# Four-layer mixer on one core: last LSTM chunk combined in parts of two steps, down-weight low halves and slot numbers computed in pieces

## What was changed

The last chunk's 12 steps are divided into parts of 2, 2, 2, 2 and 4 steps in place of 2, 2, 4 and 4, so there are 12 parts in place of 11. In `step_t` a part of two steps is combined, both halves, at the head of the step two ahead of it; a part of four has its first half combined three steps ahead and its second two ahead. Gathers from the fifth part of a chunk on wait until the part four before has been combined. The low halves of the down weights, computed before the tile loop on VectorE, are computed one third at a time at the head of slots 0, 1 and 2, and TensorE waits for them ahead of the first `down0` and no longer ahead of the first `up0`. The computation of the last chunk's slot numbers and tile experts, `give(2)`, is split: the slot numbers stay in slot 4, the tile experts move to slot 5.

```diff
--- before.py
+++ after.py
@@ -41,8 +41,8 @@
 NSLOT = 4 * len(GROUPS)
 FIRST_TILE = [n for n, (c, t, g, j) in enumerate(TILES) if j == 0]
 CHUNK_TILE = [sum(NT[:c]) for c in range(CHUNKS + 1)]
-PARTS = [(c, STEP0[c] + at, n) for c in range(CHUNKS)
-         for at, n in [(0, 2), (2, 2)] + [(at, 4) for at in range(4, STEPS_OF[c], 4)]]
+SPLIT = [[2, 2, 4], [2, 2, 4, 4], [2, 2, 2, 2, 4]]
+PARTS = [(c, STEP0[c] + sum(SPLIT[c][:k]), n) for c in range(CHUNKS) for k, n in enumerate(SPLIT[c])]
 PART_OF = [p for p, (c, s0, n) in enumerate(PARTS) for _ in range(n)]
 SLOT_OF = {}
 for _c in range(1, CHUNKS):
@@ -606,7 +606,6 @@
 
             turn_rows_in(0)
             pe.wait_ge(wu_lo_done, E)
-            pe.wait_ge(wd_lo_done, 3)
             pe.wait_ge(tids_done, 2)
             for n in range(SLOTS):
                 if n < NTT:
@@ -626,6 +625,8 @@
                     pe.wait_ge(tids_done, CHUNKS)
                 if n + 1 in STEP_AT:
                     lstm_inputs(STEP_AT[n + 1])
+                if n == 2:
+                    pe.wait_ge(wd_lo_done, 3)
                 if 2 <= n < NTT + 2:
                     down0(n - 2)
                 if n - 1 in STEP_AT:
@@ -1295,11 +1296,10 @@
                 dve.tensor_tensor(up_lo[:, e, :], up_raw[:, e, :], up_hi[:, e, :].bitcast(F32),
                                   ALU.subtract).then_inc(wu_lo_done, 1)
 
-            def low_down():
+            def low_down(c):
                 dve.wait_ge(wd_hi_done, 2)
-                for c in range(3):
-                    dve.tensor_tensor(down_at[0:CH0[c][1], :, c, 1, :], down_raw[0:CH0[c][1], :, c, 1, :],
-                                      down_at[0:CH0[c][1], :, c, 0, :].bitcast(F32), ALU.subtract).then_inc(wd_lo_done, 1)
+                dve.tensor_tensor(down_at[0:CH0[c][1], :, c, 1, :], down_raw[0:CH0[c][1], :, c, 1, :],
+                                  down_at[0:CH0[c][1], :, c, 0, :].bitcast(F32), ALU.subtract).then_inc(wd_lo_done, 1)
 
             def choose(n, part, first, second, top, runner, sel, place):
 
@@ -1367,7 +1367,7 @@
                 if c == CHUNKS - 1:
                     last.then_inc(centred, 1)
 
-            def give(c):
+            def give_rows(c):
 
                 n, at = STEPS_OF[c], slice(STEP0[c], STEP0[c] + STEPS_OF[c])
                 ceiled, through, base, before_at = (cnt[:, k, :] for k in (3, 4, 5, 6))
@@ -1376,6 +1376,10 @@
                 link(dve, dve.tensor_scalar(ceiled, COUNTS[c][:, 256 + E:256 + 2 * E], 1.0 / P, 0.5 - 0.5 / P, ALU.mult, ALU.add))
                 slots(n, NT[c], before_at, through, base, ceiled, slot0, pick0[:, :, at], place_of(c), cw[:, :, at],
                       idx[:, :, at]).then_inc(idx_done, 1)
+
+            def give_tiles(c):
+
+                through = cnt[:, 4, :]
                 experts(4 * ROWS4[c], through, tiles0[:, 0:256], tiles0[:, 256:288], WCOL,
                         tids[:, TID0[c]:TID0[c] + 4 * ROWS4[c]]).then_inc(tids_done, 1)
 
@@ -1389,7 +1393,8 @@
             summed(3)
             pick(0)
             gated(4)
-            give(0)
+            give_rows(0)
+            give_tiles(0)
             gated(5)
             summed(4)
             gated(6)
@@ -1400,11 +1405,11 @@
             pick(1)
             for e in range(4):
                 low_up(e)
-            give(1)
+            give_rows(1)
+            give_tiles(1)
             pick(2)
             for e in range(4, E):
                 low_up(e)
-            low_down()
 
             def add_h(k):
                 rows = tok[:, k * BS:(k + 1) * BS, :]
@@ -1505,8 +1510,12 @@
 
             low_rows(0)
             for n in range(SLOTS):
+                if n < 3:
+                    low_down(n)
                 if n == 4:
-                    give(2)
+                    give_rows(2)
+                if n == 5:
+                    give_tiles(2)
                 if n == 12:
                     weigh()
                 if n == 19:
@@ -1538,11 +1547,11 @@
             def step_t(s):
 
                 k = s - TAIL[0]
-                for ahead, halves in ((3, (0,)), (2, (1,))):
-                    if s + ahead in TAIL_PARTS and s + ahead > TAIL[0] + 2:
-                        combine(TAIL_PARTS[s + ahead], halves[0])
-                if s == TAIL[0]:
-                    combine(TAIL_PARTS[s + 2], 0)
+                if s + 3 in TAIL_PARTS and PARTS[TAIL_PARTS[s + 3]][2] == 4:
+                    combine(TAIL_PARTS[s + 3], 0)
+                if s + 2 in TAIL_PARTS:
+                    if PARTS[TAIL_PARTS[s + 2]][2] == 2:
+                        combine(TAIL_PARTS[s + 2], 0)
                     combine(TAIL_PARTS[s + 2], 1)
                 dve.wait_ge(gate_done, 4 * k + 1)
                 dve.scalar_tensor_tensor(out=uv[:, 1, :], in0=gact[:, 1, :], scalar=1.0, in1=cell_t[:],
@@ -1956,6 +1965,8 @@
                         pool.wait_ge(y_out[r], 16 * len(range(r, CHUNK_TILE[c + 1], 4)))
                     if c:
                         pool.wait_ge(x1_done, p)
+                elif p >= RING:
+                    pool.wait_ge(x1_done, p - RING + 1)
                 for s in range(s0, s0 + steps_in):
                     for k in range(2):
                         nc.gpsimd.indirect_dma_start(out=yg[:, k, s - STEP0[c], :], out_offset=None, in_=yrows[c],
```

## What the kernel has to compute

```python
# layer 0, experts (x is the input scaled by a gate, then added back)
xn = rms_norm(x, norm_scale)
scores = jnp.einsum('bsd,ed->bse', xn, w_router)
_, ids = jax.lax.top_k(scores, 2)
c = jnp.take_along_axis(jax.nn.softmax(scores, axis=-1), ids, axis=-1)
val, gate = jnp.split(jnp.einsum('bsd,ehd->bseh', xn, w_up), 2, axis=-1)
y = jnp.einsum('bseh,edh->bsed', val * jax.nn.silu(gate), w_down)
out = jnp.sum(jnp.take_along_axis(y, ids[..., None], axis=2) * c[..., None], axis=2) + x
# layer 1, LSTM over the steps
def step(carry, xw_t):
    prev_h, prev_c = carry
    a = xw_t + prev_h @ Wh
    i, f, o = (jax.nn.sigmoid(a[:, k * Hdim:(k + 1) * Hdim]) for k in range(3))
    g = jnp.tanh(a[:, 3 * Hdim:])
    next_c = f * prev_c + i * g
    next_h = o * jnp.tanh(next_c)
    return ((next_h, next_c), next_h)
...
x = x + ffn0(cond0(x));  x = x + ffn1(lstm(x));  x = x + ffn2(cond2(x));  x = x + ffn3(cond3(x))
```

## Baseline

| what | before |
|---|---|
| time, median of 3 runs | 838.1 us (834.88 to 839.11) |
| the profiled execution's own time | 834.41 us |
| its span | 832.6 us |
| busy: PE, DVE, ACT, POOL | 71%, 69%, 55%, 32% |
| mean granted TensorE clock | 0.872 |
| chain that ended last | PE 44%, DVE 23%, ACT 14%, issue 8%, POOL 7%, DMA 3% |

### Profiler output for the unedited kernel

How to read it: one execution, slowest core, us unless ns; L and a number is a source line. 1 busy time by engine, 2 the same in 40 slices (tenths; PEclk the granted TensorE clock), 3 DMA queues, 4 the chain that set the end, 5 groups by cost and what they waited for, 6 DMA issues and landing times.

```text
span 832.6 us, 12380 instructions
## 1 busy us (share of the span) xinstructions
PE 591.2 (71%) x3344; PEld 481.8 (58%) x3344; DVE 578.4 (69%) x1396; ACT 459.5 (55%) x998; POOL 264.7 (32%) x269
## 2 busy tenths in 40 slices
PE   6558999999999986759700006767663879999870
PEld 6448997779877765647500004545452668777650
DVE  6777876756676752676979894778844666677762
ACT  4635665456555531557789656776432446566540
POOL 0777744000730007200000000213277740077274
PEclk9999999999999999989955555987775889999995
DMA  9937633112321112000000005000012222245352
GB/s 336 357 95 276 201 85 85 31 44 52 101 74 33 26 39 67 23 0 1 0 0 0 0 0 151 1 0 1 13 55 89 86 83 80 71 122 155 98 139 61
DMA packets 67249, 65.21 MB, mean 78 GB/s; under 512 B 8306, under 2 KB 56946, under 8 KB 67188
## 3 DMA queue, kind: packets, MB, share of 16 engines
q1 hardware_dynamic: 58996, 47.52, 18.5%
q0 software_dynamic: 8192, 16.92, 7.3%
HBM read 31.34 MB, written 33.07 MB: 77 GB/s over the span
## 4 chain that ended last, share of the span: by engine, by line
PE 44%; DVE 23%; ACT 14%; issue 8%; POOL 7%; DMA 3%; POOLq 0%; DVEq 0%; SPq 0%; ACTq 0%
PE bank L581 4%; POOL xrows L1982 4%; PE bank L569 3%; PE bank L560 3%; ACT gate_s L1084 3%; PE bank L874 3%; ACT gate_s L1096 3%; PE bank L561 3%; PE bank L562 3%; PE bank L515 3%; PE bank L601 2%; PE bank L516 2%; PE bank L517 2%; POOL hrow L1961 2%; PE bank L852 1%
## 5 line engine op out<-in xcount | busy, mean ns | idle before, releaser
L1961 POOL DMA_INDIRECT hrow<-yrows,idx x64 | 60.5, 945 | 172.0 <-DMA yrows<-ysb 153.4
L1995 POOL DMA_INDIRECT hsrow<-yrows,idx x64 | 60.5, 945 | 86.3 <-DMA yrows<-ysb 67.4
L1949 POOL DMA_INDIRECT xrows<-hrow,idx x64 | 66.8, 1044 | 40.8 <-DVE idx L1336 21.6
L581 PE MATMUL bank<-wall,hT_hi 128*128 (+1 forms) x255 | 78.3, 341 | 0.5 <-DVE ysb L1461 0.5
L2001 POOL TENSOR_TENSOR wall<-wall_raw,wall 128x512 fp32r<-128x512 f32 x8 | 10.0, 1271 | 213.5 <-ACT wall L1169 213.5
L1982 POOL DMA_INDIRECT xrows<-hsrow,idx x64 | 61.8, 965 | 46.8 <-DVE idx L1336 27.6
L874 PE MATMUL bank<-wall,hT_hi 128*128 x170 | 60.7, 357 | 13.1 <-DVE hT_lo L1870 8.6
L1450 DVE SCALAR_TENSOR_TENSOR h<-bank,xg,silu 128x352 f32<-128x352 f32 x85 | 49.4, 581 | 23.8 <-PE bank L562 12.1
L689 PE MATMUL bank<-con,tiny 128*1 128x128 f32 x5 | 1.8, 352 | 86.5 <-DVE tiny L1604 86.5
L560 PE MATMUL bank<-wall,xg_hi 128*128 x170 | 59.9, 353 | 4.2 <-DVE xg_lo L1436 4.2
L991 ACT ACTIVATE silu<-bank,xg 128x352 f32<-128x352 f32 x85 | 47.3, 557 | 25.5 <-PE bank L562 25.4
(11 more groups left out here) (332 smaller groups left out, 1962.4 us busy)
## 6 DMA issues: line engine op xcount, KB each, us to landing
yrows<-ysb SPq DMA_DIRECT2D x170, 64.0 KB
xrows<-zeros SPq DMA_DIRECT2D x11, 792.0 KB, 9.1
xg<-xrows SPq DMA_DIRECT2D x19, 264.0 KB, 3.1
xg<-xrows SPq DMA_DIRECT2D x19, 256.0 KB, 2.9
wall_raw<-in_w_up SPq DMA_DIRECT2D x8, 352.0 KB, 10.7
tok<-in_x SPq DMA_DIRECT2D x4, 512.0 KB, 8.5
wall_raw<-in_w SPq DMA_DIRECT2D x2, 1024.0 KB, 6.9
out<-orow SPq DMA_DIRECT2D x8, 256.0 KB, 2.3
```

Source lines behind the costliest of these rows:

```text
L581: last = pe.matmul(y, hT_hi[0:rows, n % 2, at], weights(n, rows, DOWN0 + 2 * P * c, 2 * P), start=(c == 0), stop=(c == 2))
L1949: nc.gpsimd.indirect_dma_start(out=xrows[c], out_offset=bass.IndirectOffsetOnAxis(ap=idx[:, k, s:s + 1], axis=0), in_=hrow[:, s, :], in_of ...
L1961: nc.gpsimd.indirect_dma_start(out=yg[:, k, s - STEP0[c], :], out_offset=None, in_=yrows[c], in_offset=bass.IndirectOffsetOnAxis(ap=idx[:, ...
L1995: nc.gpsimd.indirect_dma_start(out=yg3[q % 4][:, k, j, :], out_offset=None, in_=yrows3[c], in_offset=bass.IndirectOffsetOnAxis(ap=idx[:, k ...
```

## Timing with the edit

The edit saved 0.81% of the run time.

The kernel after the change takes 830.52 us (827.88 to 831.14, 6 runs), the kernel before beside it 836.77 us (834.88 to 839.11, 6 runs): 6.25 us less by the medians, ratio 0.9919 with a 95% interval of 0.9904 to 0.9933. It is faster, by 0.8%. The profiled execution after the change is the shortest of its six.

A forecast was written before the change was run, and what follows sets the result against it. Tiles and LSTM steps following each other without slack were taken to set the end. Gains of 1.8 + 1.0 + 2.4 = 5.2 us were to bring 838.1 to 832.9 us, range 829.5 to 836.8.

The forecast's parts named there:

- the sum: Whole kernel: gains at the first tile, slots 4 and 5 and the tail, 5.2 us, from 838.1 to 832.9 us.
- the tail: Last chunk's LSTM steps: step 21's 4.87 us gather wait goes, step 25 waits for the last gather, 2.4 us gained.
- Faster: Whole kernel: faster by over 0.5%, given a chance of 0.68.
- the range: Whole kernel's time after the change: 829.5 to 836.8 us around 832.9 us.
- the second term: Slots 4 and 5: tile experts moved one slot on let TensorE continue earlier, VectorE's work unchanged, 1.0 us gained.
- the other two: First tile, net gain 1.8 us; last chunk's LSTM steps, 2.4 us left of a 4.87 us wait.
- The first tile: Tile loop's start: first rows split 2.4 us earlier, last third holds slot 2 up by 0.6 us, net 1.8 us.
- The split of the slot numbers: Slots 4 and 5: tile experts, 1.36 us ahead of tile 4's product, move one slot on, 1.0 us gained.
- What follows step 31 only shifts: Behind the last LSTM step: everything should only shift in time, with no gain or loss counted there.

## Looking back

### Why the direction was right, and which terms of the sum were not

**The main cause.** The change makes the kernel 6.25 us faster, and most of that is the front of the tile loop: VectorE's low halves no longer hold up the first tile, which starts 2.7 us earlier, and its computation of the last chunk's slot numbers and tile experts holds TensorE up for 1.47 us in place of 2.81, with no slow matmuls behind. With everything but the tail's part of the change (the tail being the last chunk's LSTM steps behind the tile loop) the kernel took 831.40 us against 836.62 us (ratio 0.9947), and its tile loop ended 5.88 us earlier. The two pieces of the front timed alone gave 1.6 us (the low halves of the down weights in slots 0 to 2, ratio 0.9981, interval 0.9964 to 0.9998) and 3.1 us (the last chunk's slot numbers and tile experts in two slots, ratio 0.9963, interval 0.9947 to 0.998), and the tail alone 1.6 us (ratio 0.9981, interval 0.9963 to 0.9999). Together 6.3 us, against 6.8 us for the whole change by its ratio: they add up within their intervals. The prediction said 1.8 + 1.0 + 2.4 = 5.2 us. Faster and the range were right, but the sum came near in part by luck: the second term was 3.1 us and not 1.0, and the other two came out smaller than forecast, though within intervals that hold the forecast.

**The first tile was right in mechanism.** The prediction let the first rows be split 2.4 us earlier, with the last third of the low halves holding slot 2 up by 0.6 us. The kernel after shows the split 2.72 us earlier and the hold-up as it was put, on TensorE ahead of the first down product:

```profile
57.66 0.38 PE L581 MATMUL bank<-wall,hT_hi 128*128 x1 [0.60 <-DVE wall L1301]
```

It did not last: tile 3's product comes 2.50 us earlier, the last chunk's slot numbers start 2.88 us earlier (61.15 against 64.03), and with the low halves alone the tile loop ends 2.70 us earlier. So in the traces the 0.6 us is not lost for good. Timed alone the piece is 1.6 us, with an interval from 0.2 to 3.0 that holds both the 1.8 us of the prediction and the 2.7 us of the trace.

**The split of the slot numbers was the step that failed.** The prediction moved the tile experts one slot on, out of the way of tile 4's product, and gave that 1.0 us, since VectorE has no less to do. Alone it made the kernel 3.1 us faster. In its trace the tile loop ends 2.64 us earlier, from two parts of about equal size. First, tile 4's product on VectorE starts 2.77 us behind the start of the slot numbers in place of 4.03 (64.03 to 68.06 in the kernel before), 1.26 us earlier. Second, the kernel before has a gap on TensorE here that the prediction had not read:

```profile
64.03 0.16 DVE L1375 COPY cnt<-bank 128x8 f32<-128x8 f32 x1
...
69.25 0.87 PE L569 MATMUL bank<-con,h 128*128 128x128 f32 x3 [2.81 <-DVE hT_lo L1456]
...
71.21 0.49 PE L560 MATMUL bank<-wall,xg_hi 128*128 x1
...
73.01 0.58 DVE L1450 SCALAR_TENSOR_TENSOR h<-bank,xg,silu 128x352 f32<-128x352 f32 x1 [0.97 <-PE bank L562]
```

After 2.81 us without work the matmuls of 352 columns start 0.29 us apart in place of 0.16, the granted clock is 0.57 of full speed over 69 to 73 us (so mostly at the level of 1.2 GHz and not 2.4 GHz), and tile 6's product (73.01) follows tile 4's by 4.95 us. With the computation in two pieces the gap is 1.55 us, the clock stays at 1.00 and the distance is 3.68 us: 1.27 us less. The Trainium skill, in TensorE: Matmul & The Clock Gate, Part 1, says that the throttled state is the default and activity is what releases it; the traces agree, with 0.57 behind the gap of 2.81 us and 1.00 where that gap was filled with products. That the clock and not VectorE's order makes this second half was tested by leaving the order of before and filling the gap with 16 products that nothing reads: the distance fell to 3.61 us and the tile loop ended 1.37 us earlier. The time of that kernel did not fall, though (ratio 1.0009, interval 0.9989 to 1.0029). So the clock's share is shown for the tile loop and not for the kernel's time. In that trace what took it back lies behind the loop, where the instructions are those of before: the LSTM steps there took 56.95 us against 56.16, and the later layers 462.4 us against 461.9. Whether the extra products caused that or it is spread between executions is open.

**In the tail the wait moved as forecast, and its size was too large in the traces.** The prediction said that the wait for a gather at step 21 goes, that the gathers are no faster, that step 25 must then wait for the last one, and that 2.4 us remain. The wait did move, from 4.87 us at step 21 to 5.03 us at step 25, and the last gather was ready to be combined 2.50 us after its issue (334.65 to 337.15), as the 2.53 us read off before. Counted from the end of the tile loop the last part is combined at 31.80 us in place of 33.66, 1.86 us earlier and not 2.4: the last gather is issued 29.30 us behind the loop's end in place of 28.72, as six gathers kept GpSimd busy for 0.99 to 1.07 us in place of 0.94. Why they did is open. But from there to the end of step 31 it takes 24.31 us in place of 22.50, so in this pair of traces the tail as a whole gains 0.05 us (56.16 to 56.11). The three rows below are steps 26, 27 and 29 with the gate inputs behind it, in the kernel after. A row gives a stretch, its length, the busy time of TensorE, its weight load, VectorE, ScalarE and GpSimd, then the granted clock, the DMA share and GB/s:

```profile
339.80:343.70 3.90, 3.78 (x14) 3.06 (x14) 2.23 (x9) 2.03 (x6) 0.00 (x0) 0.50 0.00 0
343.70:347.10 3.40, 3.38 (x22) 3.16 (x22) 1.76 (x5) 2.27 (x7) 0.00 (x0) 0.83 0.02 5
...
351.30:354.90 3.60, 3.59 (x18) 3.59 (x19) 3.12 (x7) 1.67 (x5) 0.00 (x0) 0.55 0.00 0
```

TensorE had stood idle 5.31 us ahead of the first. Steps 26, 27 and 30 take 3.85, 3.47 and 3.68 us, 2.18 us more in all than the 2.95, 2.94 and 2.93 before. The kernel before pays a like price at another place, with step 22 behind its own wait:

```profile
335.00:338.50 3.50, 3.43 (x14) 2.71 (x14) 2.10 (x8) 2.04 (x6) 2.59 (x4) 0.56 0.24 56
```

One pair of traces is thin here. The five kernels traced with the old parts needed 56.16, 56.82, 57.34, 57.13 and 56.95 us from the end of the tile loop to the end of step 31, mean 56.9; the two with the new parts and nothing else in the tail needed 56.11 and 55.35, mean 55.7. That is 1.2 us, close to the 1.6 us timed with the tail's part alone. The best readings of the term are therefore 1.2 to 1.6 us and not 2.4, but the times alone do not exclude 2.4: the interval of the tail alone is 0.1 to 3.1 us, and the whole change less the change without its tail gives 1.0 us by the medians and 2.3 us by the ratios. What the prediction left out is that a wait moved along a chain takes its slow matmuls with it. Step 26 takes 3.85 us at a clock of 0.50 behind the wait, and in the five kernels with the old parts, which combine the same part of four steps there, 2.93 to 2.95 us at 1.00. Step 27 takes 3.47 us at 0.83, and 2.94 us at 1.00 in a kernel with the whole change and TensorE kept busy in the wait of step 25. Both name the clock as the cause, though VectorE's wait was only 1.81 us in that trace, so that it does not show what the filling does in a wait of 5 us. The 0.75 us of step 30 cannot be booked to the change: behind a like wait of 2.2 to 2.5 us, step 29 ran at a clock of 0.55 to 0.69 in four of the eight kernels traced, two of them with the old parts, and at 1.00 in the other four, and step 30 took 3.67 to 3.69 us in the first four and 2.93 to 2.94 in the others.

**"What follows step 31 only shifts" was right within the spread.** From the first reciprocal behind the LSTM (at 370.75 us before, 364.95 after) to the end of the span it takes 461.9 us before and 461.2 after. The other six kernels, whose instructions there are the same, took 460.7 to 466.8 us. The 0.7 us belong to that spread.

### What to carry to other kernels

When work is moved off the head of a chain, read what each idle time ahead of TensorE is followed by: a gap of 2.8 us here cost another 1.3 us in slow matmuls, so cutting it paid twice within the loop. When a wait is taken away, follow the queue that fed it to its last item: 24 gathers at 1.25 us each set the pace, and parting them more finely moved a wait of 4.9 us to a later step and left, by the best readings, 1.2 to 1.6 us. Time the pieces alone before the gain is booked to one of them, as a sum near the measured one can stand on a term that is off by 2 us.

### What the runs showed of the hardware

- A GpSimd gather of 128 rows of 512 bytes is issued every 1.25 us, now and then 1.3 to 1.4 us. Where VectorE stood waiting for the last gather of a later part (the sixteenth or the twenty-fourth of the last chunk), it could combine 2.50 to 2.62 us after that gather's issue started, in all eight traces. The eighth gather of the last chunk took 4.33 us in the kernel before (319.63 to 323.96) and 2.50 us in the kernel after (314.19 to 316.69), with the same gathers ahead of it. In the eight traces it took 4.06 to 4.55 us four times and 2.49 to 2.60 us four times, the tail's part of the change being there in either group, and step 20 ended 15.5 to 16.0 us behind the tile loop in the first and 14.0 to 14.2 in the second. The cause was not looked for; the wait for a later gather hides the difference. The Trainium skill, in DMA: Bandwidth & Descriptors, Anatomy of one DMA, gives a fit for DMAs issued from GpSimd that for 64 KB would come to an estimate of 2.15 us; the shorter durations here are 0.35 us above it.
- Layers 1 to 3, with the same instructions, took from 460.7 to 466.8 us in eight executions. The longest, with TensorE kept busy in step 25, had a granted clock of 0.70 over 146 us of them against 0.74 to 0.77 in the others. Whether more TensorE work ahead of a stretch lowers the clock within it was not settled; a gain of 1 us in one stage is not seen through this spread without many runs. The kernel before alone, executed 33 times on one chip, took from 832.78 us at a mean granted clock of 0.879 to 838.90 us at 0.862.
